# Reciprocal roots by a quadratic and a third-order step, and six pieces of the order tables moved

## The edit

The three quadratic steps of the root become one quadratic and one third-order step. On GpSimd 12 chained operations and one more for the shift become 10 and one, on VectorE 9 and one become 7 and one. The first guess and the constants are other ones, and the scaled variance is held with another factor. Two more constant tiles are filled once at the start on GpSimd. In the tables `z_a` (both parts), `ls_next` and `c` 0 stand one place later, in batch 0's table `c` 0 one place later, `w_late` 6 one place earlier and `v` 0 two places later; `v` isn't run from batch 0's table.

```diff
--- before.py
+++ after.py
@@ -14,8 +16,11 @@
 LN_EPS = 1e-5
 MASK_PENALTY = 1e6
 HIDDEN_KEY = -1e30
-RSQRT_GUESS = 1597463007.0
-NEWTON_STEPS = 3
+ROOT_SCALE = -math.sqrt(0.375)
+FIRST_SHIFT = 1.5 / (-0.5 / ROOT_SCALE) ** (1.0 / 3.0)
+CUBIC = (-1.25 / ROOT_SCALE, 1.875)
+RSQRT_GUESS = 1596543007.0
+ROOT_OPS = 10
 
 
 
@@ -44,27 +49,27 @@
 
 
 FIRST_PLACES = {
-    0: [[], [('ln_next', 0)], [('v', 0)], [('ln_next', 1)]],
-    1: [[('ls_next', 0)], [], [('v', 1)], []],
+    0: [[], [('ln_next', 0)], [], [('ln_next', 1)]],
+    1: [[('ls_next', 0), ('v', 0)], [], [('v', 1)], []],
     2: [[], [], [('z_next', 0), ('z_next', 1)], [('c', 1)]],
     3: [[('zt', 0)], [], [], []],
     4: [[], [('zt', 1)], [('w_late', 3)], [('ye', 0), ('qk', 0)]],
     5: [[('w_late', 4)], [('qk', 1)], [], []],
     6: [[('qk', 2)], [], [('w_late', 5)], [('c', 2)]],
     7: [[('film_rows', 0)], [], [], [('qk', 3)]],
-    8: [[], [('yt', 0), ('w_late', 6)], [('ye', 1), ('w_late', 7)], [('film_rows', 1)]],
+    8: [[('w_late', 6)], [('yt', 0)], [('ye', 1), ('w_late', 7)], [('film_rows', 1)]],
     9: [[], [('bias_rows', 0)], [], []],
     10: [[], [('c', 3)], [], [('film_turn', 0)]],
     11: [[], [('yt', 1)], [], [('bias_rows', 1)]],
     12: [[], [], [('ye', 2)], []],
     13: [[('yt', 2)], [], [], []],
-    14: [[('bias_turn', 0), ('c', 0)], [], [], []],
+    14: [[('bias_turn', 0)], [('c', 0)], [], []],
     15: [[], [], [], []],
 }
 PLACES = {
     0: [[], [('ye', 3)], [], [('yt', 3), ('ln_a', 0), ('ln_a', 1)]],
-    1: [[('ls_a', 0), ('v', 0), ('ln_next', 0)], [('ln_next', 1), ('v', 1)], [('ls_next', 0)], []],
-    2: [[], [('z_a', 0), ('z_a', 1)], [], [('film_a', 0), ('z_next', 0), ('c', 1), ('z_next', 1)]],
+    1: [[('ls_a', 0), ('v', 0), ('ln_next', 0)], [('ln_next', 1), ('v', 1)], [], [('ls_next', 0)]],
+    2: [[], [], [('z_a', 0), ('z_a', 1)], [('film_a', 0), ('z_next', 0), ('c', 1), ('z_next', 1)]],
     3: [[('film_a', 1), ('hi_a', 0)], [('hi_a', 1), ('zt', 0)], [], [('zt', 1)]],
     4: [[('out_a', 0)], [('out_a', 1), ('ln_b', 0), ('ln_b', 1)], [('ls_b', 0)], [('ye', 0), ('qk', 0)]],
     5: [[], [('qk', 1)], [], [('z_b', 0), ('z_b', 1), ('yt', 0)]],
@@ -76,7 +81,7 @@
     11: [[('attn', 0)], [], [], [('y1', 0)]],
     12: [[('y1', 1), ('ln_c', 0), ('ln_c', 1), ('ls_c', 0)], [], [], [('ye', 2)]],
     13: [[('yt', 2)], [('z_c', 0), ('z_c', 1), ('film_c', 0), ('film_c', 1)], [('hi_c', 0)], []],
-    14: [[('c', 0), ('hi_c', 1)], [], [], [('out_c', 0)]],
+    14: [[('hi_c', 1)], [('c', 0)], [], [('out_c', 0)]],
     15: [[('out_c', 1)], [], [], []],
 }
 LAST_PLACES = {
@@ -202,14 +207,15 @@
         k1max = sb("k1max", [P, KC])
         k1sum = sb("k1sum", [P, KC])
         k1rec = sb("k1rec", [P, KC])
-        three_halves = sb("three_halves", [P, TT])
+        first_shift = sb("first_shift", [P, TT])
+        cubic = [sb(f"cubic_shift_{i}", [P, TT]) for i in range(2)]
         warm = sb("warm", [P, TT])
         zero_col = sb("zero_col", [P, 1])
 
         ln = {n: dict(stats=sb(f"stats_{n}", [P, TT, 6]), sum=sb(f"sum_{n}", [P, TT, 2]),
                       diff=sb(f"diff_{n}", [P, TT]), nmean=sb(f"nmean_{n}", [P, TT]), shift=sb(f"shift_{n}", [P, TT]),
-                      var=sb(f"var_{n}", [P, TT]), nhalf=sb(f"nhalf_{n}", [P, TT]), y=sb(f"rstd_{n}", [P, TT]),
-                      t=sb(f"newton_{n}", [P, TT])) for n in ("next", "last")}
+                      var=sb(f"var_{n}", [P, TT]), nscaled=sb(f"nscaled_{n}", [P, TT]), y=sb(f"rstd_{n}", [P, TT]),
+                      t=sb(f"newton_{n}", [P, TT]), u=sb(f"cubic_{n}", [P, TT])) for n in ("next", "last")}
 
 
         s_ps, m_ps, y_ps, w_ps = [
...
@@ -267,10 +274,10 @@
 
         S = {name: batch_sem(name, per) for name, per in dict(
             x_in=16, mrow_in=16, mrow_shift=1, mrow_hi=1, mrow_lo=1, mcol=1, own=1, film_now=2,
-            bn_next=12, newton_next=4 * NEWTON_STEPS + 1, z_next=4,
-            bn_a=12, newton_a=4 * NEWTON_STEPS + 1, z_a=4,
...
@@ -544,7 +551,7 @@
             batches(sp, step, lambda: None, tail)
 
 
-        def newton(pool, which, name, b):
+        def root_on_pool(pool, which, name, b):
 
 
             t = ln[which]
@@ -556,14 +563,21 @@
                 ins.then_inc(s, 1)
                 pool.wait_ge(s, at(name, b, done))
 
-            for _ in range(NEWTON_STEPS):
-                after(pool.tensor_tensor(t["t"][:, :], t["y"][:, :], t["y"][:, :], ALU.mult))
-                after(pool.tensor_tensor(t["t"][:, :], t["t"][:, :], t["nhalf"][:, :], ALU.mult))
-                after(pool.tensor_tensor(t["t"][:, :], t["t"][:, :], three_halves[:, :], ALU.add))
-                after(pool.tensor_tensor(t["y"][:, :], t["y"][:, :], t["t"][:, :], ALU.mult))
+            y, h, poly = t["y"], t["t"], t["u"]
+            after(pool.tensor_tensor(h[:, :], y[:, :], y[:, :], ALU.mult))
+            after(pool.tensor_tensor(h[:, :], h[:, :], t["nscaled"][:, :], ALU.mult))
+            after(pool.tensor_tensor(h[:, :], h[:, :], first_shift[:, :], ALU.add))
+            after(pool.tensor_tensor(y[:, :], y[:, :], h[:, :], ALU.mult))
+
+            after(pool.tensor_tensor(h[:, :], y[:, :], y[:, :], ALU.mult))
+            after(pool.tensor_tensor(h[:, :], h[:, :], t["nscaled"][:, :], ALU.mult))
+            after(pool.tensor_tensor(poly[:, :], h[:, :], cubic[0][:, :], ALU.add))
+            after(pool.tensor_tensor(poly[:, :], poly[:, :], h[:, :], ALU.mult))
+            after(pool.tensor_tensor(poly[:, :], poly[:, :], cubic[1][:, :], ALU.add))
+            after(pool.tensor_tensor(y[:, :], y[:, :], poly[:, :], ALU.mult))
             pool.tensor_tensor(t["shift"][:, :], t["nmean"][:, :], t["y"][:, :], ALU.mult).then_inc(s, 1)
 
-        def newton_fused(dve, which, name, b):
+        def root_on_dve(dve, which, name, b):
 
 
             t = ln[which]
@@ -575,14 +589,18 @@
                 ins.then_inc(s, count)
                 dve.wait_ge(s, at(name, b, done))
 
-            for _ in range(NEWTON_STEPS):
-                after(dve.tensor_tensor(t["t"][:, :], t["y"][:, :], t["y"][:, :], ALU.mult))
-                after(dve.tensor_tensor(t["t"][:, :], t["t"][:, :], t["nhalf"][:, :], ALU.mult))
-                after(dve.scalar_tensor_tensor(t["y"][:, :], t["t"][:, :], 1.5, t["y"][:, :],
-                                               ALU.add, ALU.mult), 2)
+            y, h, poly = t["y"], t["t"], t["u"]
+            after(dve.tensor_tensor(h[:, :], y[:, :], y[:, :], ALU.mult))
+            after(dve.tensor_tensor(h[:, :], h[:, :], t["nscaled"][:, :], ALU.mult))
+            after(dve.scalar_tensor_tensor(y[:, :], h[:, :], FIRST_SHIFT, y[:, :], ALU.add, ALU.mult), 2)
+
+            after(dve.tensor_tensor(h[:, :], y[:, :], y[:, :], ALU.mult))
+            after(dve.tensor_tensor(h[:, :], h[:, :], t["nscaled"][:, :], ALU.mult))
+            after(dve.scalar_tensor_tensor(poly[:, :], h[:, :], CUBIC[0], h[:, :], ALU.add, ALU.mult), 2)
+            after(dve.scalar_tensor_tensor(y[:, :], poly[:, :], CUBIC[1], y[:, :], ALU.add, ALU.mult), 2)
             dve.tensor_tensor(t["shift"][:, :], t["nmean"][:, :], t["y"][:, :], ALU.mult).then_inc(s, 1)
 
-        NEWTON = 4 * NEWTON_STEPS + 1
+        ROOT = ROOT_OPS + 1
         STATS = TT + 8
         LN_OF = {"next": ("next", x_in, x_in), "a": ("last", y0, zn), "b": ("last", x_res, zn),
                  "c": ("last", yk, zn)}
...
@@ -670,6 +688,9 @@
             pool.wait_ge(zero_set, 3)
             pool.memset(v_aug[:, :, :], 1.0).then_inc(const_set, 1)
             pool.memset(blocks[:, :], 1.0).then_inc(const_set, 1)
+            for i in range(2):
+                pool.memset(cubic[i][:, :], CUBIC[i]).then_inc(cubic_set, 1)
+            pool.wait_ge(cubic_set, 2)
             pool.wait_ge(const_set, 2)
             pool.memset(qs[0][ROW_MASK:ROW_PAD, :, :].bitcast(F32), 1.0).then_inc(first_rows_set, 1)
             pool.wait_ge(first_rows_set, 2)
...
@@ -905,13 +926,13 @@
                 settled()
                 then(dve.tensor_tensor(t["var"][:, :], t["var"][:, :], t["diff"][:, :], ALU.add))
                 settled()
-                then(dve.tensor_scalar(t["nhalf"][:, :], t["var"][:, :], -0.5, None, ALU.mult))
+                then(dve.tensor_scalar(t["nscaled"][:, :], t["var"][:, :], ROOT_SCALE, None, ALU.mult))
                 then(dve.tensor_scalar(t["y"][:, :].bitcast(I32), t["var"][:, :].bitcast(I32), -0.5,
                                        RSQRT_GUESS, ALU.mult, ALU.add))
 
 
             dve.memset(zero_col[:, :], 0.0).then_inc(const_cols, 1)
-            dve.memset(three_halves[:, :], 1.5).then_inc(ones_set, 1)
+            dve.memset(first_shift[:, :], FIRST_SHIFT).then_inc(ones_set, 1)
             dve.wait_ge(zero_set, 1)
             dve.memset(ones_two[0:1, :].bitcast(F32), 1.0).then_inc(ones_set, 1)
             dve.memset(ones_two[BIAS_LO:BIAS_LO + 1, :].bitcast(F32), 1.0).then_inc(ones_set, 1)
...
```

More of the change, by code:

```diff
@@ L1 @@
+import math
 import concourse.bass as bass
@@ L248, in film_seq_kernel @@
```

(21 more changed lines are left out.)

## What the kernel has to compute

```python
def layer_norm(x):                      # over 256 features
    m = jnp.mean(x, -1, keepdims=True); v = jnp.var(x, -1, keepdims=True)
    return (x - m) / jnp.sqrt(v + 1e-5)

def layer0(x, emb, mask):               # 16 heads of 16, softmax over 512 keys
    xn = layer_norm(x) * norm_w + norm_b
    q, k, v = xn @ q_w + q_b, xn @ k_w + k_b, xn @ v_w + v_b
    y = softmax(q @ k.T + (1 - mask) * -1e6) @ v            # per head
    scale, shift = split(silu(emb) @ emb_w + emb_b)
    h = (layer_norm(y) * sb_w + sb_b) * (1 + scale) + shift
    return x + silu(h) @ out_w + out_b

def layer1(x, emb, hidden):             # linear attention
    xn = layer_norm(x) * w + b
    q, k = softmax(xn @ Wq + bq, over 16 features), softmax(masked(xn @ Wk + bk), over tokens)
    y = q @ (k.T @ masked(xn @ Wv + bv))                    # per head
    ...                                 # as in layer0: norm, scale and shift, silu, product, residual
```

## Where the time went without the edit

| | before |
|---|---|
| time, median of 3 | 460.03 us |
| profiled execution: time, span | 459.65 us, 457.9 us |
| mean granted TensorE clock | 0.955 |
| TensorE busy | 414.6 us (91%) |
| VectorE busy | 335.8 us (73%) |
| ScalarE busy | 265.4 us (58%) |
| GpSimd busy | 100.6 us (22%) |
| chain that ended last | TensorE 70%, VectorE 15%, ScalarE 8% |
| ScalarE's `x_in` waits for VectorE's `shift_next` (start) | 2.1 us, once |
| ScalarE's `zn` waits for `rstd_last`, `shift_last` from GpSimd | 0.7 us |

### One profiled run, no edit

The page is one execution under the profiler, slowest core; times in us unless marked ns, Lnnn a source line. Parts: engine busy times, 40 slices in busy tenths (PEclk is TensorE's granted clock), DMA queues, the critical chain, the costliest instruction groups (busy, mean ns, idle before and its releaser), DMA issues.

```text
span 457.9 us, 6616 instructions
## 1 busy us (share of the span) xinstructions
PE 414.6 (91%) x2149; PEld 257.9 (56%) x2149; DVE 335.8 (73%) x784; ACT 265.4 (58%) x496; POOL 100.6 (22%) x215
## 2 busy tenths in 40 slices
PE   7787999999889999699899999799889996979887
PEld 4574365544546676456466766365446662557766
DVE  7788888788868778747878777567786851187574
ACT  4412686556695767475868486556845868320502
POOL 5980220000252400220624100221422003022000
PEclk9977999999999999979989999699999999899998
DMA  6545501413400050204200320206000000210001
GB/s 186 177 140 198 161 1 37 154 39 103 162 2 1 25 165 4 93 1 156 99 4 0 96 93 5 93 8 203 1 1 1 2 2 1 69 47 0 0 2 46
DMA packets 22256, 29.58 MB, mean 65 GB/s; under 512 B 3327, under 2 KB 12362, under 8 KB 22222
## 3 DMA queue, kind: packets, MB, share of 16 engines
q1 hardware_dynamic: 20462, 27.57, 18.6%
q10 hardware_dynamic: 1664, 1.59, 1.1%
q0 software_dynamic: 96, 0.00, 0.0%
HBM read 9.75 MB, written 2.10 MB: 26 GB/s over the span
## 4 chain that ended last, share of the span: by engine, by line
PE 70%; DVE 15%; ACT 8%; issue 4%; DMA 2%; POOL 1%; SPq 0%; ACTq 0%; DVEq 0%
PE w_ps L1236 16%; PE m_ps L1411 13%; PE y_ps L1442 12%; PE s_ps L1426 11%; DVE negmax L1142 6%; PE w_ps L1258 5%; PE y_ps L1220 2%; DVE stats_last L893 2%; PE w_ps L1345 2%; ACT probs L808 2%; PE w_ps L1363 2%; ACT zn L780 1%; PE s_ps L1236 1%; PE w_ps L1356 1%; ACT k_sb L748 1%
## 5 line engine op out<-in xcount | busy, mean ns | idle before, releaser
L1142 DVE TENSOR_REDUCE negmax<-m_ps 128x1 f32<-128x512 f32 x246 | 164.2, 684 | 61.9 <-PE m_ps L1411 60.7
L808 ACT ACTIVATE probs<-s_ps 128x512 f32<-128x512 f32 x256 | 146.5, 599 | 100.3 <-PE s_ps L1426 99.4
L1411 PE MATMUL m_ps<-k_stack,q_stack 126*128 126x512 f32 x246 | 115.3, 471 | 12.1 <-DVE negmax L1142 8.8
L1426 PE MATMUL s_ps<-q_stack,k_stack 128*128 128x512 f32 x256 | 105.4, 417 | 5.5 <-ACT probs L808 4.6
L1411 PEld LDWEIGHTS m_ps<-k_stack,q_stack 126*128 126x128 f32 x246 | 48.7, 199 | 78.1 <-DVE negmax L1142 57.3
L1442 PE MATMUL y_ps<-probs,v_aug 128*32 128x512 f32 x512 | 72.1, 630 | 0.0
L1426 PEld LDWEIGHTS s_ps<-q_stack,k_stack 128*128 128x128 f32 x256 | 50.1, 197 | 18.6 <-ACT probs L808 10.1
L560 POOL TENSOR_TENSOR newton_last<-rstd_last 128x4 f32<-128x4 f32 x27 | 5.4, 200 | 215.9 <-DVE rstd_last L909 214.5
L1258 PE MATMUL w_ps<-ident,zn 128*128 128x128 f32 x88 | 18.9, 321 | 8.7 <-ACT zn L780 5.2
L1442 PEld LDWEIGHTS y_ps<-probs,v_aug 128*32 128x32 f32 x512 | 10.3, 109 | 23.7 <-issue 21.7
L1220 PE MATMUL y_ps<-ones_two 128*128 128x512 f32 x90 | 23.0, 411 | 0.0
(11 more groups left out here) (259 smaller groups left out, 691.4 us busy)
## 6 DMA issues: line engine op xcount, KB each, us to landing
q_stack<-qk_hi SPq DMA_DIRECT2D x32, 128.0 KB
q_stack<-qk_lo SPq DMA_DIRECT2D x32, 128.0 KB
k_stack<-qk_hi SPq DMA_DIRECT2D x32, 128.0 KB
k_stack<-qk_lo SPq DMA_DIRECT2D x32, 128.0 KB
x_res<-in_x SPq DMA_DIRECT2D x4, 512.0 KB, 3.7
out<-x_res SPq DMA_DIRECT2D x3, 512.0 KB, 3.0
x_in<-in_x ACTq DMA_DIRECT2D x2, 512.0 KB, 3.9
embw<-in_L_cond_emb_w SPq DMA_DIRECT2D x1, 1024.0 KB, 5.4
```

Source lines behind the costliest of these rows:

```text
L808: act.activation(probs[:, k % 2, j, :], s_ps[j % 2][:, :], ACT.Exp).then_inc(S["exp"], 1)
L1142: dve.tensor_reduce(negmax[:, g % 2, TT * j + t:TT * j + t + 1], maximum_bank(b, TT * h + t)[:, :], AX.X, ALU.max, negate=True).then_inc(S ...
L1411: pe.matmul(maximum_bank(b, i)[:, :], qs[g][0:ROWS_SCORE, j, P * t:P * t + P], ks[g][0:ROWS_SCORE, j, :], start=True, stop=True).then_inc( ...
L1426: pe.matmul(s_ps[j % 2][:, :], ks[g][0:ROWS_SHIFTED, j, P * c:P * c + P], qs[g][0:ROWS_SHIFTED, j, :], start=True, stop=True).then_inc(S[" ...
```

## Timing with the edit

The kernel now needs 0.96% less time.

| | before | after |
|---|---|---|
| time, median, first comparison (4 runs each) | 459.7 us | 454.94 us |
| the same, second comparison (14 and 5 runs) | 459.24 us | 455.18 us |
| profiled execution: time, span | 459.65, 457.9 us | 454.29, 452.5 us |
| mean granted TensorE clock of it | 0.955 | 0.966 |
| TensorE, VectorE, ScalarE, GpSimd busy | 414.6, 335.8, 265.4, 100.6 us | 412.0, 334.2, 265.5, 96.0 us |

The ratio is 0.9904 (95% interval 0.988 to 0.9927), in the second comparison 0.9922 (0.9892 to 0.9951): 4.1 to 4.8 us faster by the medians, where 1.4 us was forecast (from 460.03 to 458.6 us).

The account below looks back on a forecast made before the run. It took the start and tail as chains of waits on VectorE's dependent root steps, with only fillers on TensorE. 460.03 - 1.6 (roots) + 0.2 (moves) = 458.6 us, 8 in 10 between 456.6 and 460.8.

Parts of the forecast that it names:

- A root on VectorE is 0.4 us shorter, and all three of the tail count in full: Last batch's tail: each root falls from 2.0 to about 1.6 us, and transposes wait for it three times, 0.4 us each.
- The start gives another 0.4 us: Start of the kernel: ScalarE waited 2.1 us for the root's result, so the shorter root saves another 0.4 us.
- GpSimd's roots count nothing, since ScalarE hardly waits for them: Middle batches: GpSimd goes from 13 to 11 small operations, but ScalarE hardly waits for it; counted as nothing.
- The moves lose 0.1 us in each of two batches: Middle-table batches: normalising after the exponential idles ScalarE some 0.7 us, against earlier scores; net 0.1 us lost in each of two.
- The lower clock was only a way to end slower, 1.3 us in the tail: Tail: transposes and fillers run 1.3 us longer at the lower clock, part of the strongest slower ending, 461.7 us; slower chance 0.10.

## Looking back

### Why the prediction was wrong

The kernel became 4.1 to 4.8 us faster, and 1.4 us was forecast (458.6 from 460.03), with 456.6 us as the lower end of the range; 454.94 us lies below it. The main cause: the shorter root saves only about 1.5 us of work on the path, and the moved pieces some 0.2 us, but with the work that follows standing earlier, less of the path runs in TensorE's stretches at 1.2 GHz. In the two profiled executions, 459.65 and 454.29 us, this makes 3.7 of 5.4 us. In a second profile of the kernel after, at 455.18 us, it makes about 3.3 of 4.45 us: 1.2 us between 289 and 300, 1.4 near 388, 1.0 in the tail and 0.2 near 231, less the 0.5 us that stretches near 133 and 382 cost. Over all executions it is about 2.4 of 4.1 us, if nothing else is at work.

Point by point:

- **A root on VectorE is 0.4 us shorter, and all three of the tail count in full.** Right. The root takes 1.59 us where it took 1.98. With two idle multiplications added to each of the tail's roots, and the same clock, the tail took 59.59 us instead of 58.40: 1.19 us for three.
- **The start gives another 0.4 us.** Wrong. The lead was there, 0.37 us when the last of the transfers that the chain waits for was issued, and was gone when it landed. The chains of waits, before and after the change:

```profile
20.27 4.40 DMA k_stack<-qk_lo
24.66 0.04 issue
```

```profile
19.90 4.72 DMA k_stack<-qk_lo
24.62 0.04 issue
```

  Other profiles agree that nothing is left of it: the first exponential began at 40.77 to 42.24 us in five profiles with the new root and at 40.45 to 40.78 in three with the old one. Why the transfer takes longer is open.

- **GpSimd's roots count nothing, since ScalarE hardly waits for them.** Wrong, in a small term. The 0.7 us that ScalarE waited for GpSimd was one wait, at the last norm of batch 0, and the end waited for it too. The timelines of ScalarE, before and after:

```profile
193.80 1.58 ACT L780 ACTIVATE zn<-yk,shift_last,rstd_last 128x256 f32<-128x256 f32 x3 [0.74 <-POOL shift_last L564]
```

```profile
193.07 2.08 ACT L801 ACTIVATE zn<-yk,shift_last,rstd_last 128x256 f32<-128x256 f32 x4 [0.16 <-POOL shift_last L578]
```

  The rows come 0.73 us earlier, of which 0.26 us is left at the next step. The size is one pair's reading: that step took 9.3 to 9.7 us in five profiles with the new root and 9.4 to 9.8 in three with the old one, all with 6.8 us of it at the lower clock.
- **The moves lose 0.1 us in each of two batches.** Wrong in sign. The lead grew by 0.10 and by 0.13 us there. The forecast set earlier scores against some 0.7 us in which ScalarE would stand idle ahead of the normalising, and that idle time did not come. With the last part of the statistics (`ls_next`) behind a maximum instead of ahead of it, TensorE makes the next scores 1.0 us earlier, so ScalarE runs that exponential without a gap and then normalises. Still, the moves with the old root took 459.61 us beside 459.38: nothing that can be measured.
- **The lower clock was only a way to end slower, 1.3 us in the tail.** This is the step that failed most: the sum held nothing for the clock, and only the slow end of the range did. It worked the other way, and in the middle of the kernel as well as in the tail. By the two profiled executions of 459.65 and 454.29 us the lead grew by 0.26 us across the stretch near 231 us, 1.18 us across that between 289 and 300, 1.25 us between 380 and 392 and 1.0 us between 446 and 450, 3.7 us together. In each of these stretches the clock was 0.53 to 0.57 before the change. Afterwards it was 1.00 in three and 0.69 in the longest; a new slow stretch near 382 us (0.79 between 380 and 388) cost 0.15 us, which is already taken off.

The ends of the two chains show what the last of these looked like. Before the change:

```profile
445.01 2.19 PE w_ps L1258 x8
447.20 4.60 PE y_ps L1220 x15
451.80 1.40 PE w_ps L1236 x12
453.20 1.41 PE m_ps L1236 x12
```

Here the 15 fillers, at the lower clock for half of their time, were what the final products waited for. After it:

```profile
444.56 0.70 DVE k_sb L1051
...
445.29 0.64 ACT at_hi L774
...
445.95 0.70 DVE at_lo L1056
...
446.70 1.10 PE w_ps L1257 x7
447.80 1.44 PE m_ps L1257 x12
```

The fillers are off the chain, and the final products wait for VectorE and ScalarE.

How firm is this? The direct terms and the clock in each stretch are read from traces. What the clock costs can be told apart from what the work costs, since eight profiled executions do the same work with different amounts of it at the lower clock. Each pair of columns gives the time between two first exponentials, or from the last exponential to the end, and how much of it ran at 1.2 GHz (from the starts in ScalarE's timelines and the granted clock), all in us:

| root, tables | batch 2, steps 12 to 15 | at 1.2 GHz | batch 3, steps 14 to 15 | at 1.2 GHz | tail | at 1.2 GHz |
|---|---|---|---|---|---|---|
| old, old | 21.44 | 10.2 | 4.53 | 3.4 | 60.60 | 3.4 |
| old, old, unused copy | 20.17 | 6.8 | 3.12 | 0 | 60.59 | 4.8 |
| old, new | 21.41 | 10.2 | 4.40 | 3.5 | 59.48 | 0.6 |
| new, old | 21.82 | 10.2 | 3.13 | 0 | 59.01 | 3.4 |
| new, new | 20.25 | 6.8 | 3.13 | 0 | 58.40 | 0 |
| new, new, second profile | 20.26 | 6.8 | 3.13 | 0 | 58.43 | 0 |
| new, new, unused copy | 21.83 | 10.2 | 3.12 | 0 | 58.96 | 3.4 |
| new, new, tail's roots as long as before | 20.25 | 6.8 | 3.13 | 0 | 59.59 | 0.8 |

In the first two stretches the time goes with the clock, whatever root and tables the kernel has: 20.2 to 20.3 us or 21.4 to 21.8 us, and 3.1 us or 4.4 to 4.5 us. In the tail both count: the old roots take 59.5 us at full clock and 60.6 us with 3.4 us at the lower one, the new roots 58.4 and 59.0 us. (The 0.6 and 0.8 us, and 1.4 of the 4.8, lie at the very end of the span.)

Four findings from whole executions go with it. The new root alone, with the old tables, gave 3.5 us by the medians (455.88 beside 459.38) and 3.0 us by the ratio (0.9934) for 1.5 us of direct saving. One unused copy of 0.65 us on ScalarE cost the new kernel 1.8 to 2.0 us by the medians (1.1 to 1.9 by the ratios) and the old one 0.7 us. Over nine executions of the new kernel the mean clock was 0.9628, over 40 of the old one 0.9563; as half clock is the only other level, that is 2 x (1 - 0.9563) x 457.6 = 40 us at 1.2 GHz against 34 us. And with the tail's roots made long again the tail kept the 1.0 us of the clock.

Open is how much of the average gain is the clock's. Among the executions of the old kernel alone, the 7 with a clock of 0.961 and more took 458.2 us and the 22 with 0.955 and less 459.7 us, 1.5 us for 9 us of lower clock. By that rate 6 us fewer would explain only 1.0 us of the 2.4. But where the slow stretches fall matters more than how long they are in all: 3.4 us of them cost 1.4 us near 388, 0.27 near 231 and at most 0.15 near 382. Why the new kernel meets the cheaper places more often was not settled. Nor was why the clock stays up near 231 us in all three profiles that have both the new root and the moves without the copy, and in none of the other five.

The Trainium skill, page "TensorE: Matmul & The Clock Gate", section "Part 1: The HAM clock gate", says that the watch on TensorE's activity runs freely and doesn't start anew with a kernel, so that the same kernel meets it differently from run to run. The traces agree: the first stretch at the lower clock behind the start began between 22.1 and 24.0 us in these eight profiles, and later ones moved with it (that near 194 us began between 192.7 and 194.7, in the same order).

### What to carry to other kernels

Price a saving on each place of the path where a row shows the wait that ends last, even a single wait of 0.7 us, and follow a lead at the start to the landing of the next transfer before counting it. Then look at the granted clock stretch by stretch: where work on TensorE runs at the lower level on the path, an earlier or later arrival of well under a microsecond can be worth more than a microsecond either way, so the range must be wide on both sides. A single profiled execution tells which stretches were slow in it, not what the kernel does on average. To tell the clock from the work, compare the same piece of work over all profiles at hand, with its time at the lower clock beside it; an unused copy of known length, put into both kernels, is a cheap test of how much of a difference is alignment.

### What the runs showed of the hardware

- The last transfer into the key stack that the chain waits for was issued 0.37 us earlier and landed at the same time (4.72 us instead of 4.40 from issue to landing). In eight profiles the same transfer took 4.4 to 5.9 us.
- A dependent VectorE instruction on a 128x4 tile starts 0.20 us behind the one before it, and 0.26 to 0.28 us behind it where the second is one of the combined ones (438.65 to 438.93, 439.32 to 439.59, 439.59 to 439.85); the third-order step, with one combined instruction more, cost 0.27 us more than the quadratic one.
- 3.4 us at the lower clock cost between nothing and 0.15 us between steps 13 and 14 of batch 3 (7.6 to 7.7 us with them, 7.6 without; ScalarE holds most of the path there), 0.27 us near 231, 0.6 us (near 406) or 1.1 us (near 446) in the tail, and 1.4 us near 388. 3.4 us more of it near 231 cost another 1.4 us, and between 289 and 300 they cost 1.2 us or more.
